# A recommender tower on one core: four batch tiles written out in place of a loop of three and a copy

## The chip, the core and the metric

The kernel runs on one core of a Trainium2 chip. The core has five engines with their own instruction streams: TensorE (PE, with its weight loads as PEld), VectorE (DVE), ScalarE (ACT), GpSimd (POOL) and SyncE (SP). They meet only at semaphores. The metric is device time in microseconds, the median of several runs.

## What is computed

For 512 rows of 32 ids each, 32 table lookups give an embedding of 32 fields by 32 columns. Two layers of a compressed interaction network follow, and then a small multi-layer head. Cut to what matters:

```python
e = jnp.stack([tbl_h[ids[:, h]] for h in range(32)], axis=1)   # 512 x 32 x 32
x0 = prev = e
for W in (filter_0, filter_1):                                 # 128 features each
    z = jnp.einsum('bhd,bmd->bhmd', x0, prev).reshape(b, h * m, d)
    prev = jax.nn.relu(jnp.einsum('bpd,pn->bnd', z, W[0]))
    outs.append(prev)
z = jnp.sum(jnp.concatenate(outs, axis=1), axis=-1)            # 512 x 256
h = jnp.concatenate([z, dense_ctx], axis=1)
h = jnp.maximum(h @ W_top1 + b_top1, 0.0)
h = jnp.maximum(h @ W_top2 + b_top2, 0.0)
y = h @ W_top3
```

## The kernel before

The batch is cut into BT = 4 tiles of 128 rows. A tile has UPT = 8 units of J = 4 columns, so there are 32 units. Each unit is STEPS = 32 steps; a step is one column (of 4) and one group of HB = 4 fields (of 8). Nothing schedules the work: each engine's program is written by hand as a stream, and the steps at which side jobs are slipped in stand in constants (AT_PRODUCT, AT_LAYER1, AT_HI5, AT_FINISH and so on).

**TensorE.** In each step it makes y_ps = cur x f1 for one column and four fields, as three matmuls (lines 392 to 394: the high part by the high part, the high by the low, the low by the high), into one of YB = 6 PSUM banks. Ahead of them it waits until the bank has been emptied (lines 385 and 387: semaphore macs or scaled_done), and at step 0 for hi_done and lo_done (lines 380 and 381). At steps 7, 9, 11, 13 and 18 it slips in layer 1 of the next unit (line 342, line 345 for the last part) from the products z.

**ScalarE and VectorE.** They empty the banks in turn: ScalarE multiplies a bank by x into the tile scaled (line 522), VectorE multiplies and adds into it (line 674). At steps 2, 5 and 8 VectorE makes the products of layer 1 for the next unit (lines 555 and 551), at step 30 it adds the finished sums of the unit before (line 598, or 595 for the first unit of a tile). ScalarE also makes the copies and casts, and in unit 6 of each tile but the last it permutes the freshly gathered rows.

**GpSimd.** For each unit and each pair of columns it adds up the rows of scaled in a tree of three instructions (line 299; 4.6, 2.4 and 1.3 us) and a last one (line 305). Between the pairs it issues the gathers of the next tile's rows (line 277), 8 in unit 0 and 6 in each of units 1 to 4, in each tile but the last.

**SyncE.** It spreads each unit's transposed x over a_rows and b_rows, in a loop of its own over the units, which the change leaves alone.

**The loop.** The programs of TensorE, VectorE, ScalarE and GpSimd each call batch_tiles with their body(t, last). batch_tiles runs the body in a hardware loop for t = 0, 1, 2 and then writes it out once more with t = 3. In the loop t lives in a register, so each wait for a value that depends on t is preceded by an instruction that computes that value, and each pass ends with a compare and a branch on each of the four engines. In the copy for t = 3 the values are constants.

Of the kernel before, what the change touches and what calls it, by code (L numbers as in the profile page):

```python
# [7 lines left out]
BT = BATCH // P  # L8
# [66 lines left out]
def tower(nc, ids, tables, w1a, w1b, w1s, f1, eye, dense_t, wt1, bt1, wt2, bt2, wt3, out):  # L75
# [3 lines left out]
    with ctx:  # L79
# [122 lines left out]
        block = ctx.enter_context(nc.Block())  # L202

        def batch_tiles(engine, body):
            with engine.Fori(0, BT - 1) as t:
                body(t, False)
            body(BT - 1, True)

        def turn(copy, c):

# [64 lines left out]
        def _(pool):  # L275
# [32 lines left out]
            def body(t, last):  # L308
                h = 0
                for u in range(UPT):  # L310
# [4 lines left out]
                    for pair in range(2):  # L315
                        add_up(unit, u, pair, t + 1 if u == 0 and pair == 0 and not last else None,
                               tiles=1 if last and u == UPT - 1 and pair == 1 else 2)
                        if not last:
                            for _ in range(GATHERS[u] // 2):
                                gather(h, ids_next)  # L320
                                h += 1

            batch_tiles(pool, body)

        @block.tensor
        def _(pe):
# [40 lines left out]
            def body(t, last):  # L367
                for u in range(UPT):
                    unit = t * UPT + u
                    look, look2 = not (last and u == UPT - 1), not (last and u >= UPT - 2)  # L370
                    for q in range(STEPS):
# [22 lines left out]
                        nc.tensor.matmul(bank, lo, f1_hi[:, cols], start=False, stop=True).then_inc(y_ready, 1)  # L394

            batch_tiles(pe, body)

            pe.wait_ge(mlp_in, 16 * 5)
# [45 lines left out]
        def _(act):  # L444
# [45 lines left out]
            def body(t, last):  # L490
                for u in range(UPT):
                    unit = t * UPT + u
                    look, look2 = not (last and u == UPT - 1), not (last and u >= UPT - 2)
                    for q in range(STEPS):
# [25 lines left out]
                        for r in range(HB):  # L520
# [3 lines left out]
                            if (r + 1) % (HB // SUMS) == 0:  # L524
                                mul.then_inc(scaled_done, 1)

            batch_tiles(act, body)

            for part, (lo_t, hi_t) in enumerate(Z2_PARTS):
# [200 lines left out]
```

## Time and profile before

| | us |
|---|---|
| median of 3 timed runs (913.89 to 914.46) | 913.92 |
| the profiled execution | 915.7 |
| its span, first to last instruction | 913.9 |
| PE busy (93% of the span) | 852.8 |
| DVE busy (84%) | 763.3 |
| POOL busy (77%) | 705.9 |
| ACT busy (71%) | 652.1 |

Times in the rows count from the start of the span. The main part runs from 57.20, the first y_ps matmul, to about 890; the first y_ps matmuls of tiles 1, 2 and 3 are at 267.55, 478.20 and 687.68. A busy PE is not PE at its peak, so the argument goes by the length of units and by idle time, not by busy shares. Idle time in brackets is that of the engine just ahead of the instruction, with what ended it; "issue" means that the profile shows nothing that the engine waited for.

### The profile page before, as it was taken

How to read it: one execution, taken by the hardware profiler on the slowest of the kernel's cores; microseconds unless marked ns; L12 is line 12 of the kernel's file. 1: busy time of each engine (PE TensorE's matmuls, PEld its weight loads, DVE VectorE, ACT ScalarE, POOL GpSimd, SP SyncE). 2: the span in 40 equal slices, each digit the busy share in tenths (PEclk: the TensorE clock that was granted, in tenths of full speed). 3: DMA queues.
4: the chain of work that ended last, by engine and by line, in shares of the span. 5: the costliest groups of instructions: out<-in, count | busy, mean ns of one | idle time of the engine just before them, and what ended most of it. 6: DMA issues, size and time to landing. Idle time of an engine off the chain costs nothing.

```text
span 913.9 us, 16731 instructions
## 1 busy us (share of the span) xinstructions
PE 852.8 (93%) x3467; PEld 646.0 (71%) x3467; DVE 763.3 (84%) x2299; ACT 652.1 (71%) x2202; POOL 705.9 (77%) x394
## 2 busy tenths in 40 slices
PE   0089999999989999999989999999999999999997
PEld 0067777777777777777767777777777777777783
DVE  1179888899988888999877898998888988988883
ACT  2067777777777777778767777877777777787782
POOL 6717899998776999999675899799876677766781
PEclk9999999999999999999999999999999999999999
DMA  6023322122322212233230223323212222222000
GB/s 192 12 76 79 80 70 56 48 72 74 76 79 78 56 46 71 72 80 78 76 79 19 69 73 80 80 79 80 62 39 57 70 76 76 76 75 75 2 1 0
DMA packets 47763, 60.24 MB, mean 66 GB/s; under 512 B 11433, under 2 KB 22185, under 8 KB 47658
## 3 DMA queue, kind: packets, MB, share of 16 engines
q1 hardware_dynamic: 43562, 56.99, 23.0%
q0 software_dynamic: 4096, 2.11, 1.5%
q8 instruction: 35, 0.57, 0.3%
q14 instruction: 70, 0.57, 0.2%
HBM read 54.99 MB, written 4.07 MB: 65 GB/s over the span
## 4 chain that ended last, share of the span: by engine, by line
PE 86%; DVE 5%; issue 4%; POOL 3%; ACT 1%; DMA 0%; DVEq 0%; ACTq 0%
PE y_ps L392 24%; PE y_ps L394 24%; PE y_ps L393 23%; PE cur_ps L342 12%; POOL rows L277 3%; DVE scaled L674 3%; DVE z L555 1%; PE y_ps L434 1%; PE cur_ps L345 1%; DVE sums L682 0%; DVE z L598 0%; PE y_ps L353 0%; PE a_ps L332 0%; DMA rows<-tbl,ids_all 0%; DMA ids_all<-ids 0%
## 5 line engine op out<-in xcount | busy, mean ns | idle before, releaser
L522 ACT ACTIVATE scaled<-y_ps,x 128x128 f32<-128x128 f32 x2048 | 585.6, 374 | 163.5 <-PE y_ps L394 160.5
L674 DVE SCALAR_TENSOR_TENSOR scaled<-y_ps,x,scaled 128x128 f32<-128x128 f32 x2048 | 564.9, 342 | 91.7 <-PE y_ps L394 87.8
L299 POOL TENSOR_TENSOR scaled<-scaled 128x2048 f32<-128x2048 f32 (+2 forms) x192 | 532.0, 2771 | 125.8 <-DVE scaled L674 66.7
L392 PE MATMUL y_ps<-f_hi,cur_hi 128*128 128x512 f32 x1024 | 453.4, 443 | 6.5 <-issue 4.9
L394 PE MATMUL y_ps<-f_hi,cur_lo 128*128 128x512 f32 x1024 | 400.7, 391 | 0.0
L393 PE MATMUL y_ps<-f_lo,cur_hi 128*128 128x512 f32 x1024 | 400.1, 391 | 0.0
L392 PEld LDWEIGHTS y_ps<-f_hi,cur_hi 128*128 128x128 f32 x1024 | 192.7, 188 | 76.9 <-DVE scaled L674 29.4
L393 PEld LDWEIGHTS y_ps<-f_lo,cur_hi 128*128 128x128 f32 x1024 | 192.9, 188 | 64.9 <-issue 29.8
L394 PEld LDWEIGHTS y_ps<-f_hi,cur_lo 128*128 128x128 f32 x1024 | 192.5, 188 | 41.5
L342 PE MATMUL cur_ps<-z,f 128*128 128x512 f32 x256 | 131.6, 597 | 3.3 <-DVE z L555 3.2
L277 POOL DMA_INDIRECT rows<-tbl,ids_next x96 | 91.3, 951 | 27.1 <-issue 20.5
L555 DVE TENSOR_TENSOR z<-a_ps,b_rows 128x1024 f32<-128x1024 f32 x62 | 75.0, 1210 | 0.0
L342 PEld LDWEIGHTS cur_ps<-z,f 128*128 128x128 f32 x256 | 47.0, 189 | 19.1 <-DVE z L555 7.8
L305 POOL TENSOR_TENSOR sums<-scaled 128x256 f32<-128x256 f32 x64 | 46.9, 732 | 11.4 <-POOL scaled L299 5.8
L353 PE MATMUL a_ps<-ident,scaled 128*128 128x128 f32 x4 | 1.1, 427 | 46.2 <-ACT scaled L214 46.2
L277 POOL DMA_INDIRECT rows<-tbl,ids_all x32 | 30.7, 960 | 12.1 <-issue 9.4
L457 ACT CAST zp<-a_ps 128x512 fp32r<-128x512 f32 x32 | 18.8, 586 | 29.3 <-DVE a_ps L551 26.7
L353 PEld LDWEIGHTS a_ps<-ident,scaled 128*128 128x128 f32 x4 | 0.7, 216 | 46.2 <-issue 46.2
L598 DVE SCALAR_TENSOR_TENSOR z<-sums,z 128x512 f32<-128x512 f32 x29 | 32.2, 1110 | 0.1
L569 DVE TENSOR_TENSOR zp<-a_ps,zp 64x512 fp32r<-64x512 f32 x32 | 22.2, 695 | 1.6 <-ACT zp L457 0.7
L574 DVE SCALAR_TENSOR_TENSOR cur_lo<-cur_ps,cur_hi 128x512 fp32r<-128x512 f32 x32 | 21.8, 680 | 2.1 <-ACT cur_hi L461 2.1
L453 ACT COPY a_ps<-a_rows 128x512 f32<-128x512 f32 x31 | 19.0, 614 | 4.8 <-issue 4.8
(61 smaller groups left out, 204.3 us busy)
## 6 DMA issues: line engine op xcount, KB each, us to landing
b_rows<-xt_dram SPq DMA_DIRECT2D x248, 128.0 KB
a_rows<-xt_dram SPq DMA_DIRECT2D x124, 64.0 KB, 1.9
b_rows<-xt_dram SPq DMA_DIRECT2D x124, 64.0 KB
xt_dram<-xt SPq DMA_DIRECT2D x62, 64.0 KB
rows<-tbl,ids_next POOLq DMA_INDIRECT x96
wt_sb<-wt SPq DMA_DIRECT2D x2, 512.0 KB, 8.3
rows<-tbl,ids_all POOLq DMA_INDIRECT x32
scaled<-w1a SPq DMA_DIRECT2D x1, 256.0 KB, 3.2
```

What stands on the lines that cost most here:

```text
L277: pool.indirect_dma_start(out=rows[:, h, :], out_offset=None, in_=tables[h], in_offset=bass.IndirectOffsetOnAxis(ap=ids_tile[:, h:h + 1], ...
L299: nc.gpsimd.tensor_tensor(t[:, :, 0:half, :], t[:, :, 0:half, :], t[:, :, n - half:n, :], ALU.add).then_inc(pool_chain, 1)
L305: nc.gpsimd.tensor_tensor(sums[:, u % 2, 2 * pair:2 * pair + tiles, :], t[:, :, 0, :], t[:, :, 1, :], ALU.add).then_inc(sums_done, tiles)
L342: nc.tensor.matmul(cur_ps[:, :], f0[:, c, :], z[:, c, :], start=(c == 0), stop=False)
L392: nc.tensor.matmul(bank, hi, f1_hi[:, cols], start=True, stop=False)
L393: nc.tensor.matmul(bank, hi, f1_lo[:, cols], start=False, stop=False)
L394: nc.tensor.matmul(bank, lo, f1_hi[:, cols], start=False, stop=True).then_inc(y_ready, 1)
L522: mul = nc.scalar.mul(scaled[:, (u % 2) * J + j, row + r, :], y_ps[step % YB][:, r, :], x[:, u, j, h:h + 1])
L555: nc.vector.tensor_tensor(z[:, lo_c:hi_c, :], a, b_rows[:, lo_c:hi_c, :], ALU.mult).then_inc(products, 1)
L569: nc.vector.tensor_tensor(zp[half, :], a_ps[half, :], zp[half, :].bitcast(f32), ALU.subtract).then_inc(lo5_done, 1)
L598: nc.vector.scalar_tensor_tensor(z2[:, :, :], sums[:, parity, :, :], 0.0, z2[:, :, :], ALU.max, ALU.add).then_inc(finished, 1)
L674: nc.vector.scalar_tensor_tensor(a, y_ps[step % YB][:, r, :], x[:, u, j, h:h + 1], a, ALU.mult, ALU.add).then_inc(macs, 1)
```

## The change

batch_tiles loses its hardware loop. The body is written out four times on each of the four engines, with t a number:

```diff
         def batch_tiles(engine, body):
-            with engine.Fori(0, BT - 1) as t:
-                body(t, False)
-            body(BT - 1, True)
+            for t in range(BT):
+                body(t, t == BT - 1)
```

Every line below moves up by one. No instruction that computes or moves data is added, removed or put in another order. The register arithmetic of the loop goes (in one pass 272 such instructions on TensorE, 623 on VectorE, 161 on ScalarE, 79 on GpSimd), and so do the branches. The programs in memory become longer: TensorE's from 2,043 to 3,484 instructions as written, VectorE's from 1,994 to 2,942, ScalarE's from 1,343 to 2,368, GpSimd's from 339 to 519.

On TensorE, the end of the loop's pass and the start of the copy behind it, before the change (f_hi and f_lo are the parts of f1, cur_hi and cur_lo those of layer 1's result; what is waited for stands in brackets):

```order
L385 REGISTER_ALU
L392 MATMUL y_ps<-f_hi,cur_hi 128x512 [waits macs]
L393 MATMUL y_ps<-f_lo,cur_hi 128x512
L394 MATMUL y_ps<-f_hi,cur_lo 128x512
L205 REGISTER_ALU
L205 COMPARE_AND_BRANCH
L392 MATMUL y_ps<-f_hi,cur_hi 128x512 [waits scaled_done,lo_done,hi_done]
L393 MATMUL y_ps<-f_lo,cur_hi 128x512
L394 MATMUL y_ps<-f_hi,cur_lo 128x512
```

The same place after it, between the last step of tile 0 and the first of tile 1:

```order
L391 MATMUL y_ps<-f_hi,cur_hi 128x512 [waits macs]
L392 MATMUL y_ps<-f_lo,cur_hi 128x512
L393 MATMUL y_ps<-f_hi,cur_lo 128x512
L391 MATMUL y_ps<-f_hi,cur_hi 128x512 [waits scaled_done,lo_done,hi_done]
L392 MATMUL y_ps<-f_lo,cur_hi 128x512
L393 MATMUL y_ps<-f_hi,cur_lo 128x512
```

The two instructions of the loop and the register instruction are gone; the waits and the matmuls are the same.

On VectorE, around line 598 in the loop before the change (macs chains the multiply-adds of line 674, y_ready comes from TensorE):

```order
L672 REGISTER_ALU
L674 SCALAR_TENSOR_TENSOR scaled<-y_ps,x,scaled 128x128 [waits macs]
L591 ISA
L598 SCALAR_TENSOR_TENSOR z<-sums,z 128x512 [waits finished,sums_done]
L666 REGISTER_ALU
L672 REGISTER_ALU [waits y_ready]
L674 SCALAR_TENSOR_TENSOR scaled<-y_ps,x,scaled 128x128 [waits macs]
L672 REGISTER_ALU
L674 SCALAR_TENSOR_TENSOR scaled<-y_ps,x,scaled 128x128 [waits macs]
```

And after it:

```order
L673 SCALAR_TENSOR_TENSOR scaled<-y_ps,x,scaled 128x128 [waits macs] x3
L597 SCALAR_TENSOR_TENSOR z<-sums,z 128x512 [waits finished,sums_done]
L673 SCALAR_TENSOR_TENSOR scaled<-y_ps,x,scaled 128x128 [waits macs,y_ready]
L673 SCALAR_TENSOR_TENSOR scaled<-y_ps,x,scaled 128x128 [waits macs] x3
L673 SCALAR_TENSOR_TENSOR scaled<-y_ps,x,scaled 128x128 [waits y_ready,scaled_done]
```

The multiply-adds follow each other with nothing between them; line 598, now 597, stands at the same place among them.

On GpSimd, one pair of columns and the gathers behind it, in the loop before the change:

```order
L299 TENSOR_TENSOR scaled<-scaled 128x2x512 [waits pool_chain]
L302 REGISTER_ALU
L299 TENSOR_TENSOR scaled<-scaled 128x2x256 [waits pool_chain]
L302 REGISTER_ALU
L304 REGISTER_ALU [waits pool_chain]
L305 TENSOR_TENSOR sums<-scaled 128x256 [waits finished]
L277 DMA rows<-tbl,ids_next 128x32 x4
```

And after it:

```order
L298 TENSOR_TENSOR scaled<-scaled 128x2x512 [waits pool_chain]
L298 TENSOR_TENSOR scaled<-scaled 128x2x256 [waits pool_chain]
L304 TENSOR_TENSOR sums<-scaled 128x256 [waits finished,pool_chain]
L276 DMA rows<-tbl,ids_next 128x32 x4
```

Line 305, now 304, loses the two register instructions ahead of it; the gathers keep their place.

## Rows read from the trace of the kernel before

**Rows 1.** The page: its span, and the chain that ended last by engine

```profile
span 913.9 us, 16731 instructions
PE 86%; DVE 5%; issue 4%; POOL 3%; ACT 1%; DMA 0%; DVEq 0%; ACTq 0%
```

**Rows 2.** Busy time by unit: stretch and length, engines (instructions), clock, DMA share, GB/s

```profile
239.24:267.55 28.31, 26.01 (x108) 19.52 (x106) 25.11 (x80) 20.36 (x71) 18.80 (x9) 1.00 0.27 73
449.65:478.20 28.55, 25.96 (x108) 19.53 (x106) 25.10 (x80) 20.34 (x71) 19.08 (x9) 1.00 0.30 78
661.86:687.68 25.82, 25.82 (x107) 19.71 (x106) 23.44 (x76) 19.70 (x69) 18.09 (x8) 1.00 0.25 65
267.55:293.34 25.79, 25.79 (x106) 19.89 (x107) 20.95 (x67) 19.61 (x67) 17.68 (x10) 1.00 0.20 54
478.20:505.53 27.33, 27.33 (x106) 21.01 (x107) 21.05 (x67) 19.84 (x67) 17.37 (x10) 0.94 0.17 47
687.68:713.36 25.68, 25.68 (x108) 19.79 (x106) 22.82 (x73) 20.15 (x70) 18.09 (x8) 1.00 0.23 58
293.34:319.50 26.16, 25.96 (x107) 19.71 (x106) 23.60 (x74) 19.70 (x69) 23.68 (x15) 1.00 0.26 69
713.36:739.39 26.03, 25.92 (x107) 19.70 (x106) 23.61 (x73) 19.69 (x69) 18.08 (x8) 1.00 0.22 62
396.54:422.80 26.26, 25.96 (x107) 19.70 (x106) 23.86 (x73) 19.70 (x69) 24.03 (x15) 1.00 0.29 74
422.80:449.65 26.85, 26.29 (x107) 19.63 (x106) 24.30 (x70) 21.04 (x70) 21.93 (x11) 1.00 0.26 70
842.12:867.78 25.66, 25.66 (x107) 19.64 (x105) 22.84 (x69) 19.70 (x68) 18.08 (x8) 1.00 0.09 23
```

**Rows 3.** TensorE in order of time at the three tile seams: start, us, [idle before]

```profile
267.55 0.49 PE L392 MATMUL y_ps<-f_hi,cur_hi 128*128 128x512 f32 x1 [2.30 <-issue]
...
478.20 0.79 PE L392 MATMUL y_ps<-f_hi,cur_hi 128*128 128x512 f32 x1 [2.59 <-issue]
...
687.68 0.39 PE L392 MATMUL y_ps<-f_hi,cur_hi 128*128 128x512 f32 x1
```

**Rows 4.** Busy time and granted clock behind the second seam, columns as in rows 2

```profile
478.20:481.60 3.40, 3.40 (x8) 2.72 (x9) 0.44 (x2) 2.26 (x6) 3.40 (x1) 0.52 0.10 26
```

**Rows 5.** VectorE's multiply-adds by line, in tile 1 and in tile 3

```profile
L674 DVE SCALAR_TENSOR_TENSOR scaled<-y_ps,x,scaled 128x128 f32<-128x128 f32 x512 | 141.1, 341 | 22.9 <-PE y_ps L394 22.5
L674 DVE SCALAR_TENSOR_TENSOR scaled<-y_ps,x,scaled 128x128 f32<-128x128 f32 x511 | 141.4, 343 | 22.5 <-PE y_ps L394 19.9 <-ACT scaled L522 1.6 <-DVE scaled L674 0.2
```

**Rows 6.** GpSimd in order of time, pieces of tiles 1, 2 and 3

```profile
292.30 0.74 POOL L305 TENSOR_TENSOR sums<-scaled 128x256 f32<-128x256 f32 x1 [0.22 <-POOL scaled L299]
...
395.55 2.42 POOL L299 TENSOR_TENSOR scaled<-scaled 128x1024 f32<-128x1024 f32 x1
...
417.24 4.64 POOL L299 TENSOR_TENSOR scaled<-scaled 128x2048 f32<-128x2048 f32 x1
421.96 2.40 POOL L299 TENSOR_TENSOR scaled<-scaled 128x1024 f32<-128x1024 f32 x1
...
575.76 0.97 POOL L277 DMA_INDIRECT rows<-tbl,ids_next  x1 [2.69 <-issue]
...
813.85 1.30 POOL L299 TENSOR_TENSOR scaled<-scaled 128x512 f32<-128x512 f32 x1
815.28 0.73 POOL L305 TENSOR_TENSOR sums<-scaled 128x256 f32<-128x256 f32 x1
```

**Rows 7.** TensorE in order of time: the first layer-1 matmul of unit 6, tile 1

```profile
428.31 0.70 PE L342 MATMUL cur_ps<-z,f 128*128 128x512 f32 x1 [0.56 <-DVE z L555]
```

**Rows 8.** VectorE in order of time: line 598 in units 4 and 5 of tile 1, then tile 3

```profile
396.52 2.00 DVE L598 SCALAR_TENSOR_TENSOR z<-sums,z 128x512 f32<-128x512 f32 x1
...
422.78 2.13 DVE L598 SCALAR_TENSOR_TENSOR z<-sums,z 128x512 f32<-128x512 f32 x1
...
816.31 0.68 DVE L598 SCALAR_TENSOR_TENSOR z<-sums,z 128x512 f32<-128x512 f32 x1
```

## The prediction

> **What bounds the kernel now.** I read the chain of work that ended last first: PE carries 86% of it, DVE 5%, and 4% is "issue", time in which an engine waited for nothing the profile shows [rows 1]. So the end moves when PE stops less, and not when another engine gets faster. Then I cut the span at the first y_ps matmul of each unit and asked for PE's busy time in each window. A unit is 32 steps of three matmuls plus the layer-1 matmuls of the next unit. The floor is plain: the undisturbed seventh unit of the last tile takes 25.66 us with PE busy for all of it [rows 2]. I call the tiles 0 to 3 and the units of a tile 0 to 7; tiles 0 to 2 run in the loop, tile 3 is the copy behind it. That copy is already what the change makes of every tile, so its units are the model for the others, apart from what only tiles 0 to 2 do (32 gathers on GpSimd and one early permute on ScalarE).
>
> Against the floor, four things stand out in [rows 2]. Unit 7 of tiles 0 and 1 takes 28.31 and 28.55 us, that of tile 2, which falls out of the loop, 25.82. Unit 0 of tile 2 takes 27.33, that of tile 1 25.79, that of tile 3 25.68. Unit 1 takes 26.16 in the loop and 26.03 behind it. Units 5 and 6 take 26.26 and 26.85 in the loop; behind it unit 6 is at the floor.
>
> **The jumps back.** At both jumps PE stands idle before the first matmul of the next tile, 2.30 and 2.59 us, ended by "issue" [rows 3]. The same matmul, with the same three waits, follows without idle time at 687.68, where the loop falls through [rows 3]. So the data was there, and it is the jump that costs, on PE's own sequencer. The other three engines jump too, but PE is late by itself, so their jumps lie beside it. Written out, the seam between tiles 0 and 1 is the seam that the trace shows at 687.68. The terms are 28.31 - 25.82 = 2.49 and 28.55 - 25.82 = 2.73, in sum 5.22 us. The first matmul after a pause also lasts 0.49 in place of 0.39 [rows 3], which is the 25.79 - 25.68 = 0.11 of unit 0 of tile 1.
>
> **The clock behind the second jump.** In the 3.40 us after 478.20 the granted clock is 0.52, which is the lower level, 1.2 GHz, for nearly all of it [rows 4]. PE did nothing for 2.59 us before that; after the first jump, at 2.30 us, the clock stayed. Unit 0 of tile 2 pays 27.33 - 25.68 = 1.65 us for it. Without the pause I expect no fall at this place. That makes 5.22 + 0.11 + 1.65 = 6.98 us.
>
> **The register arithmetic.** In the loop each wait that depends on the tile has its value computed by a REGISTER_ALU ahead of it; written out, the value is a constant. On PE and ScalarE this is hidden: units at the floor exist in both forms. On VectorE the multiply-adds take 341 ns in the loop and 343 ns behind it [rows 5], and the idle time before them is waiting for PE in both, so I cost it at nothing; its cover is the execution of the instruction before, and VectorE has idle time to spare. Two small traces of it are left. Unit 1 is 0.13 us longer in the loop; three tiles make 0.4 us. It could also be the gathers' doing (GpSimd is busy 23.68 us of that unit in the loop, 18.08 behind it [rows 2]), so its bounds are 0 and 0.4; I take 0.4, since tile 3 runs the very code that VectorE gets there. And on GpSimd, line 305 of a tile's first half follows line 299 after 0.22 us in the loop and after 815.28 - 813.85 - 1.30 = 0.13 behind it [rows 6]. That is 0.08 to 0.09 us for each unit, and it adds up, because GpSimd runs without a pause through units 1 to 5 of the tiles with gathers.
>
> **Units 5 and 6.** This is the term I know least. PE waits in unit 6 for 0.56 us at its first layer-1 matmul, for the product of line 555 [rows 7]. VectorE is late with that product because line 598 just ahead of it, 0.68 us when alone (816.31), took 2.00 and 2.13 us [rows 8]. Both times line 598 ended 0.55 us after GpSimd's line 299 ended: 395.55 + 2.42 = 397.97 against 396.52 + 2.00 = 398.52, and 421.96 + 2.40 = 424.36 against 424.91 [rows 6, 8]. So it stands behind the GpSimd instruction that was running when it came. In tile 3 there are no gathers, GpSimd is ahead, and line 598 is free. The change leaves the gathers in, so the meeting stays. What moves is the phase: GpSimd gains up to 5 times 0.08 us by unit 5, but line 598 also comes some 0.2 us earlier, by the 0.11 and 0.13 us that units 0 and 1 lose less. The net is a tenth or two for each of the two waits. Bounds: nothing is gained, or the meeting goes altogether, which gives (26.26 - 25.66) + (26.85 - 25.66) + (25.82 - 25.66) = 1.95 us a tile and 5.85 us in all. I take 0.35 us a tile, 1.05 us, near the lower end, since the nearest row, the 0.08 us, is small against meetings of 1.3 us.
>
> **The sum.** 6.98 + 0.4 + 1.05 = 8.43 us. The profiled execution took 915.7 us, 1.8 us beyond its span of 913.9, so 907.3 us. The median of the timed runs is 913.92, 1.8 us under the profiled execution; 1.65 of these are what the lower clock cost, so the timed runs may well have been without it. Then they have only 6.78 to lose, and end at 907.1. If they had it too, they end at 905.5. I say 907.3. Everything around the tiles, the prologue and the last layers, is the same work and is left as it is.
>
> **Rivals.** *The meeting goes away.* GpSimd's phase shifts by just enough that line 598 falls between two of its instructions in units 3 to 5. For it: 2.00 us of meeting at 396.52 need only 1.3 us of shift to end. Against it: both engines move the same way, and GpSimd's own gain is 0.08 us a unit. The time is 915.7 - 6.98 - 0.4 - 5.85 = 902.5 us.
>
> *The jump is not what costs.* If the 2.30 and 2.59 us belonged to something that stays, straight-line code that must be fetched as well, or a wait that the profile doesn't name, only the 0.4 us would go: 915.3 against the profiled execution, no difference against the median. For it: the profile says "issue" and not "branch". Against it: the seam at 687.68. The Trainium skill bears on this: "Advanced Engine Details and Errata", section "Control Flow Timing", puts a compare-and-branch at about 108 ns; by that figure two jumps would give back 0.22 us and the time would be an estimated 915.5. The trace's 2.30 and 2.59 us of idle time speak against taking that figure for the whole price of a jump back.
>
> *GpSimd falls behind.* It is slower that way. Its loop body is short and ran three times; written out, all of it is new to the engine each time. At 575.76 it stood idle 2.69 us for "issue" [rows 6]. If such a stop came in each tile and put line 598 against the start of the 4.64 us instruction (417.24, [rows 6]) in place of the 2.4 us one, line 598 would take 4.64 + 0.55 = 5.19 us, 4.5 more than alone. VectorE's slack covers about 0.7 of that (the 1.32 us more at 396.52 cost unit 5 only 26.26 - 25.66 = 0.60), so 3.8 us are left for each of two units, 7.6 in place of the present 0.60 + 1.19 = 1.8 a tile: 17.4 more, 915.7 - 7.4 + 17.4 = 925.7 us. It decides from 2.5 us a tile on, where it eats the 7.4 us that the jumps and unit 1 give. Against it: tile 3, straight code too, shows no such stop.
>
> **How the numbers follow.** Forecast 0.75, its own range 904.8 (the timed runs had the lower clock and units 5 and 6 gain a little more) to 909.3 (nothing from unit 1 and from units 5 and 6, 908.7, and 0.6 for part of a stretch at the lower clock elsewhere). The meeting gone 0.14, the jump innocent 0.06, GpSimd behind 0.05. A measurement here tells about 0.2%, 1.8 us, from no change. Faster is 0.75 + 0.14 = 0.89, same 0.06, slower 0.05. The range for 8 in 10 goes from 903.5, to take in part of the first rival, to 909.3.
>
> **What would show it.** Right: no idle time ended by "issue" before the matmuls at the tile seams, unit 7 of every tile at 25.7 to 25.9 us, the clock at 1.00 through tile 2, unit 1 at 26.03 in all tiles, units 5 and 6 of tiles 0 to 2 still at 26.0 to 26.8, with line 598 (597 in the new text) between 0.7 and 2.1 us. Wrong: idle time on PE for "issue" inside the tiles, a new "issue" stop on GpSimd in each tile, or unit times of the second half that grow.

## The result, and the profile after

The kernel with all four tiles written out takes 903.21 us (median of four runs, 902.78 to 903.35). The kernel before, on the same chip, took 914.19 (913.89 to 914.91). The ratio is 0.9872, with an interval of 0.9854 to 0.989. That is faster, as forecast, by more than forecast: 907.3 us was predicted, and the range ended at 903.5, 0.3 us above the measured time.

The page of the profiled execution of after (903.08 us, of which 901.3 are its span), to be held against [rows 1]:

```profile
span 901.3 us, 13715 instructions
PE 85%; DVE 8%; POOL 3%; issue 2%; ACT 1%; DMA 0%
```

"Issue" has gone from 4% of the chain to 2%. The windows of after, cut at the first y_ps matmul of a unit as in [rows 2], columns as there. First unit 7 of tiles 0, 1 and 2, then unit 0 of tiles 1 and 2, unit 1 of tile 1, and units 5 and 6 of tile 1:

```profile
238.60:264.42 25.82, 25.82 (x107) 19.71 (x106) 23.45 (x76) 19.74 (x69) 18.06 (x8) 1.00 0.24 67
445.64:471.46 25.82, 25.82 (x108) 19.71 (x106) 23.45 (x76) 19.74 (x69) 18.06 (x8) 1.00 0.23 60
652.76:678.88 26.12, 25.93 (x107) 19.71 (x106) 23.74 (x77) 19.74 (x69) 18.07 (x8) 1.00 0.26 72
264.42:290.10 25.68, 25.68 (x108) 19.79 (x106) 22.74 (x72) 20.20 (x70) 18.47 (x10) 1.00 0.26 67
471.46:497.13 25.67, 25.67 (x107) 19.79 (x106) 22.73 (x72) 20.24 (x70) 18.48 (x10) 1.00 0.27 72
290.10:316.14 26.04, 25.92 (x107) 19.71 (x106) 23.63 (x73) 19.75 (x69) 23.57 (x15) 1.00 0.25 64
393.24:419.32 26.08, 25.94 (x108) 19.71 (x106) 23.70 (x72) 19.75 (x69) 23.96 (x15) 1.00 0.27 70
419.32:445.64 26.32, 26.02 (x108) 19.64 (x106) 23.95 (x70) 21.07 (x70) 21.69 (x11) 1.00 0.28 70
```

The first number behind the stretch is its length, the second PE's busy time. The 28.31 and 28.55 us of before are 25.82 and 25.82, and the clock behind the second seam is 1.00 in place of 0.94. TensorE in order of time at the first two seams has no idle time in brackets any more (compare [rows 3]):

```profile
264.42 0.39 PE L391 MATMUL y_ps<-f_hi,cur_hi 128*128 128x512 f32 x1
...
471.46 0.39 PE L391 MATMUL y_ps<-f_hi,cur_hi 128*128 128x512 f32 x1
```

Where all the time went is told by three larger windows. Of before, tiles 0 to 2, tile 3, and what comes behind the first matmul of the last step:

```profile
57.20:687.68 630.48, 622.37 (x2544) 474.54 (x2545) 559.81 (x1707) 477.64 (x1635) 520.70 (x287) 1.00 0.26 69
687.68:888.86 201.18, 201.07 (x836) 155.73 (x834) 178.35 (x563) 156.46 (x539) 144.06 (x64) 1.00 0.21 55
888.86:913.86 25.00, 20.22 (x56) 9.28 (x54) 9.88 (x11) 6.14 (x13) 5.69 (x5) 0.93 0.00 0
```

And of after:

```profile
56.98:678.88 621.90, 619.73 (x2544) 473.61 (x2545) 558.82 (x1707) 478.34 (x1635) 520.90 (x287) 1.00 0.27 69
678.88:880.08 201.20, 201.09 (x835) 155.75 (x834) 178.40 (x562) 156.76 (x539) 143.96 (x64) 1.00 0.21 55
880.08:901.26 21.18, 18.46 (x56) 8.70 (x54) 7.76 (x11) 6.15 (x13) 5.93 (x5) 1.00 0.00 0
```

Tiles 0 to 2 gained 630.48 - 621.90 = 8.58 us, where the prediction's sum says 8.43. Tile 3 is unchanged (201.18 and 201.20). The first matmul comes 0.22 us earlier. And the last layers take 21.18 us in place of 25.00: 3.82 us which the prediction put at nothing. Together that is 12.6 us, the difference of the spans (913.9 - 901.3). The medians differ by 10.98 us only; the 1.6 us between them are, by an estimate, one fall of TensorE's clock: the profiled execution of before has two, at 478.20 and in the last layers.

**What happened in the last layers.** When the last step's first matmul starts, GpSimd still has the last columns to add up and VectorE has line 598 (597 in after) to do for the unit before. The two come at nearly the same moment. Both engines of before in order of time, and TensorE's matmul that waits for the reduced sums:

```profile
889.41 2.35 POOL L299 TENSOR_TENSOR scaled<-scaled 128x1024 f32<-128x1024 f32 x1
...
889.46 2.86 DVE L598 SCALAR_TENSOR_TENSOR z<-sums,z 128x512 f32<-128x512 f32 x1
...
899.03 0.33 PE L408 MATMUL a_ps<-ident,z_all 128*128 128x128 f32 x1 [2.04 <-DVE z_all L603]
```

And of after:

```profile
880.65 0.68 DVE L597 SCALAR_TENSOR_TENSOR z<-sums,z 128x512 f32<-128x512 f32 x1
...
880.66 2.89 POOL L298 TENSOR_TENSOR scaled<-scaled 128x1024 f32<-128x1024 f32 x1
...
888.14 0.33 PE L407 MATMUL a_ps<-ident,z_all 128*128 128x128 f32 x1
```

In before GpSimd was ahead by 0.05 us, and line 598 took 2.86 us: it ended 0.56 us after GpSimd's instruction. In after the recorded starts are 0.01 us apart, line 597 took its 0.68 us, and GpSimd's instruction took 2.89 us in place of 2.35. So one of the two stands behind the other, though neither waits there for a semaphore of the other: that the engines meet only at semaphores, as said at the start, is not the whole of it. A difference of 0.01 us tells no order, however: with one jump (below) the profile has GpSimd at 885.92 and VectorE at 885.93, and VectorE still took its 0.68 us. VectorE's way to the end is the late one here, so the first order costs PE a pause of 2.04 us and the second costs nothing. The Trainium skill, "SBUF — State Buffer", section "SBUF: two separate sides", says that a VectorE instruction with two SBUF inputs, as line 598 is, and a GpSimd instruction that reads SBUF contend for a shared pair of ports as for an exclusive lock, which whoever starts first holds for its whole instruction; the four durations above agree.

The pause had a second price. Behind it the granted clock of before was at the lower level, 1.2 GHz, for 3.41 us (the window below, columns as in [rows 2]), and the matmuls of line 434 took 8.80 us on the chain, where those of line 433 take 7.11 in after:

```profile
901.33:904.74 3.41, 3.41 (x5) 1.35 (x5) 0.00 (x0) 1.32 (x3) 0.00 (x0) 0.50 0.00 0
```

So of the 3.82 us some 2.1 are the order of two instructions, and 1.69 the clock.

### The profile page after: what moved, and what is told of

It is laid out like the page before. It is cut to its first block, busy times and chain, and to the rows that moved or that the text cites. A ratio compares the mean times of both kernels' runs of the same rounds, so it can differ in the third digit from the quotient of the medians.

```text
span 901.3 us, 13715 instructions
## 1 busy us (share of the span) xinstructions
PE 847.8 (94%) x3467; PEld 644.0 (71%) x3467; DVE 760.1 (84%) x2299; ACT 653.1 (72%) x2202; POOL 706.5 (78%) x394
## 4 chain that ended last, share of the span: by engine, by line
PE 85%; DVE 8%; POOL 3%; issue 2%; ACT 1%; DMA 0%
PE y_ps L393 23%; PE y_ps L391 23%; PE y_ps L392 23%; PE cur_ps L341 13%; DVE scaled L673 5%; POOL rows L276 3%; DVE z L597 1%; DVE z L554 1%; PE cur_ps L344 1%; PE y_ps L433 1%; DVE cur_lo L573 1%; DVE z L583 0%; PE y_ps L416 0%; PE a_ps L331 0%; PE y_ps L424 0%
## 5 line engine op out<-in xcount | busy, mean ns | idle before, releaser
L597 DVE SCALAR_TENSOR_TENSOR z<-sums,z 128x512 f32<-128x512 f32 x29 | 29.8, 1029 | 0.1
L633 DVE TENSOR_TENSOR f_lo<-scaled,f_hi 128x4096 fp32r<-128x4096 f32 x1 | 4.4, 4425 | 21.4 <-POOL sums L283 21.4
```

Source lines behind the costliest of these rows:

```text
L597: nc.vector.scalar_tensor_tensor(z2[:, :, :], sums[:, parity, :, :], 0.0, z2[:, :, :], ALU.max, ALU.add).then_inc(finished, 1)
```

## Experiments

TensorE's clock falls in some executions of the kernel before and not in others, none to three times, so that runs of that kernel beside the experiments spread from 911.8 to 918.3 us (median of the first 23: 915.5). Ratios are against these; where two versions are compared with each other, it is by their own profiles.

### The last meeting decided the other way

*In the kernel before*, GpSimd is made to wait with its last columns until VectorE has done line 598:

```diff
             def add_up(unit, u, pair, staged=None, tiles=2):
...
                 level = sum(len(x) for x in TREES[:pair])
+                if tiles == 1:
+                    pool.wait_ge(finished, unit + 2)
```

> The kernel before, with one wait more: GpSimd's last sum (the last pair of the last unit) starts only when VectorE's line 598 of that unit is done. Theory of the race (in the kernel before, GpSimd's line 299 came 0.04 us ahead of line 598 in the last unit, line 598 took 2.86 us in place of 0.68, the last layers started 2.2 us later and TensorE's clock fell in them, 1.7 us): 914.2 - 3.9 = 910.3 us, or 912.0 if the clock falls all the same. Rival, that the 3.8 us which the end of the program gained come from the straight-line code: no change, 914.2.

Measured: 913.2 us (911.84 to 914.21, ten runs), ratio 0.9975 (0.9961 to 0.9989). The time misses the forecast, which started from 914.2 where the median of before beside it is 915.5; the mechanism came as expected. The two engines in order of time:

```profile
891.47 0.69 DVE L600 SCALAR_TENSOR_TENSOR z<-sums,z 128x512 f32<-128x512 f32 x1
...
892.33 2.37 POOL L301 TENSOR_TENSOR scaled<-scaled 128x1024 f32<-128x1024 f32 x1 [0.84 <-ACT scaled L524]
```

The window of the last layers, columns as in [rows 2]:

```profile
890.87:912.36 21.49, 18.53 (x56) 8.70 (x54) 7.80 (x11) 6.14 (x13) 5.44 (x5) 1.00 0.00 0
```

The last layers take 21.49 us, close to after's 21.18, in a kernel that still has its loops, and the clock there is 1.00. The medians differ by 2.3 us, about the size of the order alone. In the profile the last layers give back 3.5 us, and the clock falls behind both jumps (unit 0 of tiles 1 and 2 takes 27.40 and 27.42 us).

*In the kernel after*, an extra instruction on VectorE makes it arrive second:

```diff
+        spare = sb("spare", [P, FEATS])
...
                         if q == AT_FINISH:
+                            if last and u == UPT - 1:
+                                nc.vector.memset(spare[:, :], 0.0)
                             finish(unit - 1, (u + 1) % 2, (u - 1) % UPT)
```

> The changed kernel, with one small memset of 128x128 on VectorE ahead of line 597 of the last unit, so that GpSimd's line 298 comes first there. Theory of the race: line 597 takes 2.5 to 2.9 us, the end comes 2.2 us later and with the fall of the clock 3.9 us: 903.2 + 3.9 = 907.1 (905.5 without the fall). Rival, that the straight-line code made the end shorter: 903.4, the memset alone.

Measured: 906.13 us (905.38 to 907.24, four runs), ratio 0.9902 (0.9873 to 0.9932). The two engines in order of time:

```profile
880.51 2.36 POOL L299 TENSOR_TENSOR scaled<-scaled 128x1024 f32<-128x1024 f32 x1
...
880.65 2.77 DVE L598 SCALAR_TENSOR_TENSOR z<-sums,z 128x512 f32<-128x512 f32 x1
```

The windows of the last layers, and of the stretch behind PE's pause in them:

```profile
879.95:904.32 24.37, 19.76 (x56) 9.78 (x54) 9.91 (x12) 6.14 (x13) 5.70 (x5) 0.93 0.00 0
890.52:893.93 3.41, 3.10 (x10) 2.55 (x11) 0.00 (x0) 2.52 (x5) 0.00 (x0) 0.50 0.00 0
```

Losing the meeting costs the written-out kernel about 2 us in the runs where the clock stayed (905.38 and 905.66 against the medians 903.21 and 903.66 of after) and about 3.5 in the two where it fell. Both runs together show the mechanism: the 3.82 us belong to who comes first in the last unit, with or without loops.

*After again*, with the loop variable under another name, asks whether after's order holds from one set of runs to the next:

```diff
-            for t in range(BT):
-                body(t, t == BT - 1)
+            for tile in range(BT):
+                body(tile, tile == BT - 1)
```

> The changed kernel once more, beside the others of this call. 903 us, the granted clock 1.0 in every execution, and no execution over 904.5: the kernel before spreads over 6 us by the number of clock falls behind its pauses, and this one has no pause of over 2 us for them.

Measured: 903.66 us (902.53 to 904.47, four runs), ratio 0.987 (0.9854 to 0.9887). Its time is after's again, and no run reaches the 905.4 us of a lost meeting. In its profile both engines start at 880.32, and line 597 takes its 0.68 us.

### Which engine's jump costs

Each kernel here is the one before with some engines written out and the others in their loops. batch_tiles takes a switch:

```diff
-        def batch_tiles(engine, body):
+        def batch_tiles(engine, body, written=False):
+            if written:
+                for t in range(BT):
+                    body(t, t == BT - 1)
+                return
             with engine.Fori(0, BT - 1) as t:
                 body(t, False)
             body(BT - 1, True)
```

*TensorE alone* written out:

```diff
-            batch_tiles(pe, body)
+            batch_tiles(pe, body, written=True)
```

> TensorE's program written out, the other three still in their loops. Theory (the jump is paid on TensorE, the others' jumps lie beside it): the two pauses of TensorE go, 5.3 us, and the others' pauses of 2.3 to 2.6 us are covered by the six banks, up to about 1 us at each seam: 907 to 910 us with the last unit's race lost as before, 903 to 906 if it is won. Rival (the slowest of four jumps is paid, whoever makes it): 913 to 914.

Measured: 914.25 us (913.09 to 916.23, ten runs), ratio 0.9995 (0.9979 to 1.0012): nothing. A miss for my theory, and close to its rival's 913 to 914. The chain at the first seam, in order of time (start, us, engine, line):

```profile
266.76 2.57 issue
...
270.57 1.22 DVE z L559
271.93 0.67 PE cur_ps L346
```

VectorE stands 2.57 us at its own jump. PE, which no longer stops there, meets the gap a few instructions later, at a bank and at the product of line 559:

```profile
269.83 0.50 PE L396 MATMUL y_ps<-f_hi,cur_hi 128*128 128x512 f32 x1 [0.52 <-ACT scaled L526]
...
271.93 1.10 PE L346 MATMUL cur_ps<-z,f 128*128 128x512 f32 x2 [1.15 <-DVE z L559]
```

Unit 0 of tiles 1 and 2 then takes 27.85 and 28.22 us, where it takes 25.68 in after. And in the last unit line 598 (602 in this text) came second again, by 0.05 us, and took 2.86 us.

*TensorE and VectorE* written out:

```diff
-            batch_tiles(pe, body)
+            batch_tiles(pe, body, written=True)
...
-            batch_tiles(dve, body)
+            batch_tiles(dve, body, written=True)
```

> TensorE and VectorE written out, ScalarE and GpSimd in their loops. With TensorE alone written out VectorE's jump (2.57 us of 'issue') came to the end of the chain at each seam and cost 2.0 to 2.4 us. Theory (each jump stands right behind the next): ScalarE's jump is now what TensorE waits for, 1 to 2.2 us at each seam, by the copy of line 453 that the product of line 555 needs: 905 to 908 us with the last unit's race won. Rival (ScalarE's jump is covered by the banks): 903 to 904.

Measured: 908.53 us (906.7 to 910.96, four runs), ratio 0.992 (0.9899 to 0.9941). Now ScalarE's pause is the one that comes into the way. ScalarE at the first seam, in order of time:

```profile
268.13 0.59 ACT L457 COPY a_ps<-a_rows 128x512 f32<-128x512 f32 x1 [2.38 <-issue]
```

PE waits 0.90 us for line 559 in its turn. Against after, unit 0 is 1.95 us longer in tile 1 (27.63 us), and 3.77 in tile 2 (29.44), where the clock fell as well. Tiles 0 to 2 together take 629.22 us, with TensorE alone written out 628.61 and in after 621.90: what this kernel gains over TensorE alone it gains in the last unit, where the meeting is won and the last layers take 21.16 us.

*TensorE, VectorE and ScalarE* written out, GpSimd's loop left:

```diff
-            batch_tiles(act, body)
+            batch_tiles(act, body, written=True)
```

(with the two edits above)

> TensorE, VectorE and ScalarE written out, GpSimd still in its loop. Theory (GpSimd's jump lies in slack, its register arithmetic moves only the phase): 903 to 904 us. Rival (GpSimd's jump is paid as VectorE's is when TensorE alone is written out): 906 to 908.

Measured: 903.91 us (903.4 to 904.91, four runs), ratio 0.9879 (0.9863 to 0.9896), which can't be told from after's 0.9872. Tiles 0 to 2 take 622.81 us. GpSimd's jump lies in its slack.

*The other three* written out, TensorE's loop left:

```diff
-            batch_tiles(pool, body)
+            batch_tiles(pool, body, written=True)
...
-            batch_tiles(act, body)
+            batch_tiles(act, body, written=True)
...
-            batch_tiles(dve, body)
+            batch_tiles(dve, body, written=True)
```

> VectorE, ScalarE and GpSimd written out, TensorE still in its loop. Theory: TensorE keeps its two pauses of 2.3 to 2.6 us, only the 0.4 us of unit 1 and 1 us of units 5 and 6 go: 912.5 to 913.5 us with the last unit's race lost, 909 if it is won. Rival (any jump that goes helps): 907 to 910 with the two seams shorter than 2.5 us.

Measured: 909.1 us (907.66 to 912.08, eight runs), ratio 0.9941 (0.9923 to 0.9958). The meeting in the last unit is won, and PE's pauses stay, as TensorE in order of time shows at the first two seams:

```profile
266.98 0.49 PE L396 MATMUL y_ps<-f_hi,cur_hi 128*128 128x512 f32 x1 [2.43 <-issue]
...
475.88 0.49 PE L396 MATMUL y_ps<-f_hi,cur_hi 128*128 128x512 f32 x1 [1.53 <-issue]
```

The rival's terms are met as well: 909.1 lies within its 907 to 910, and both pauses are under 2.5 us. Most of the gain, though, lies elsewhere than at the seams: the last layers take 21.14 us in place of 25.00, and unit 0 of tile 2 takes 25.82 in place of 27.33, since the clock did not fall. The first pause is no shorter than in before (2.43 and 2.30); the second is, by 1.1 us, and the next experiment says what is known of that.

*One jump in place of two* on every engine:

```diff
-            with engine.Fori(0, BT - 1) as t:
+            with engine.Fori(0, BT - 2) as t:
                 body(t, False)
+            body(BT - 2, False)
             body(BT - 1, True)
```

> The loop runs tiles 0 and 1, tiles 2 and 3 are written out behind it: one jump back in place of two. Theory (each jump costs 2.5 to 2.7 us and now and then a fall of the clock, 1.7 us): 2.6 to 4.3 us less than the kernel before with the last unit's race lost, 911 to 913 us; 907 to 909 if it is won. Rival (the price lies in having a loop at all, its registers): no more than 1 us less.

Measured: 907.38 us (906.84 to 908.39, four runs), ratio 0.9912 (0.9895 to 0.993). The meeting in the last unit is won (the last layers take 21.13 us), and the time lies in the range forecast for that. One pause is left, at the seam that still jumps (TensorE in order of time):

```profile
269.24 0.49 PE L393 MATMUL y_ps<-f_hi,cur_hi 128*128 128x512 f32 x1 [2.79 <-issue]
...
477.12 0.39 PE L393 MATMUL y_ps<-f_hi,cur_hi 128*128 128x512 f32 x1
```

So the pause belongs to the jump: unit 7 of tile 1 takes 25.79 us here, where it took 28.55. TensorE's program in after has no jump, and no idle time ended by "issue" stands before its matmuls at a seam. The Trainium skill, "Runtime: NRT & Kernel Launch", section "Instruction fetch mechanics", says that a taken branch to a target outside the fetched window has to wait for a fetch; the pauses of 1.5 to 2.8 us on three engines agree with that, and the page gives no figure to hold against them.

The traces show the fetch itself. Packets of instructions come on two DMA queues, q8 and q14. On q8 (number of packets, MB, share) before and after have, in their pages:

```profile
q8 instruction: 35, 0.57, 0.3%
q8 instruction: 27, 0.44, 0.2%
```

With TensorE's loop left alone it is 35 as well, with TensorE alone written out 27, so this queue goes with TensorE's program. In after a packet comes about every 30 us, and PE has no idle time for "issue" in the four tiles: straight code is fetched too, without a pause. At a jump one comes out of turn. With only TensorE looping, the DMA view of 263.6 to 267.0, PE's first pause, has

```profile
q8 instruction: 1, 0.02, 2.8%
```

It starts at 263.71, and the first matmul follows 3.27 us later. At the other jumps of TensorE profiled here a packet on q8 starts 2.7 to 3.4 us ahead of that matmul, and there is none at the seams without a jump. The short pause of 1.53 us fits: there the packet started at 473.16, 0.80 us ahead of the last matmul of the tile, where at the same seam of before it started 0.05 us behind it. That PE waits for this packet is read from the order of events; no run moved the fetch by itself.

### The meetings inside the tiles

The waits of PE in units 5 and 6 were still there in after, with 1.83 and 1.99 us for line 597. The second, from VectorE in order of time, tile 1:

```profile
419.20 1.99 DVE L597 SCALAR_TENSOR_TENSOR z<-sums,z 128x512 f32<-128x512 f32 x1
```

Two kernels moved line 597 (598) from step 30 to step 25, farther ahead of the products that it delays:

```diff
-AT_FINISH = 30
+AT_FINISH = 25
```

*In after:*

> The changed kernel with line 597 (and the reduction behind it) at step 25 in place of 30, away from the product at step 2 of the next unit. Theory (TensorE waits at step 6 because VectorE comes late from line 597): the meetings with GpSimd stay, 0.7 to 2.1 us each, but the waits of step 6 go in units 1, 5, 6 and 7, 0.35 x 4 + 0.1 + 1.4 + 0.9 + 0.1 + 1.4 = 5.3 us: 898 us. Rival (the wait at step 6 is the transfer's or ScalarE's): 903.

Measured: 915.93 us (915.04 to 917.74, ten runs), ratio 1.001 (1.0 to 1.0019). A clear miss: 12 us slower than after. The view of waits (waiter, releaser: us in all, times, longest) has a new leader:

```profile
PE y_ps L391 <- DVE scaled L673: 10.1, 18, 2.6
```

One of its cases in order of time, on GpSimd, VectorE and TensorE:

```profile
576.44 4.59 POOL L298 TENSOR_TENSOR scaled<-scaled 128x2048 f32<-128x2048 f32 x1
...
577.30 4.28 DVE L597 SCALAR_TENSOR_TENSOR z<-sums,z 128x512 f32<-128x512 f32 x1
...
582.68 0.50 PE L391 MATMUL y_ps<-f_hi,cur_hi 128*128 128x512 f32 x1 [2.57 <-DVE scaled L673]
```

At step 25 line 597 meets GpSimd in nearly all units, and VectorE has no idle time there that could absorb it: PE waits for banks instead.

*In before:*

> The kernel before with line 598 at step 25. Theory: the waits of step 6 go (some 6.7 us) and the last unit's race can't come up (2.2 us and a clock fall less): 904 to 907 us. Against the changed kernel with the same move (expected 898), what is left is the two jumps alone, 5.3 us and their clock falls of 1.7 us each: 5 to 9 us. Rival, that the race and the meetings were part of the loop's price: a difference of under 4.

Measured: 927.26 us (925.57 to 928.61, four runs), ratio 1.0137 (1.012 to 1.0154). A miss too, for the same reason (10.0 us of waits for line 674), with the jumps on top of it, in the view of waits:

```profile
PE y_ps L392 <- issue: 6.9, 2, 3.5
```

A jump here costs PE 3.5 us. Written out against looped is 11.3 us in this pair, more than the 5 to 9 that were forecast for the jumps alone, though neither kernel loses the last meeting (line 597 or 598 at step 25 is done before GpSimd's last columns). In the two profiles it is 9.9 us: 6.9 are the two pauses, which were put at 5.3, and the clock fell behind both (0.51 and 0.52 in the 3.40 us from 270.71 and from 485.52).

VectorE does have idle time in after: some 2.75 us of a unit at steps 12 to 22, waiting for PE. So line 597 was moved into it: it runs at step 13 and adds up the sums of the unit two back, which takes four buffers for sums in place of two. The last unit needs a second line 597 for the unit one back, at step 18:

```diff
-AT_FINISH = 30
+AT_FINISH = 13
...
-        sums = sb("sums", [P, 2, J, FEATS])
+        sums = sb("sums", [P, 4, J, FEATS])
...
-                if pair == 0:
-                    pool.wait_ge(finished, unit + 1)
-                nc.gpsimd.tensor_tensor(sums[:, u % 2, 2 * pair:2 * pair + tiles, :], t[:, :, 0, :], t[:, :, 1, :],
+                if pair == 0 and unit >= 4:
+                    pool.wait_ge(finished, unit - 1)
+                nc.gpsimd.tensor_tensor(sums[:, u % 4, 2 * pair:2 * pair + tiles, :], t[:, :, 0, :], t[:, :, 1, :],
...
+            dve.sem_inc(finished, 1)
+            dve.sem_inc(z2_reduced, 1)
...
-                        if q == AT_FINISH:
-                            finish(unit - 1, (u + 1) % 2, (u - 1) % UPT)
-                            if u == 0:
-                                reduce_z2(unit - 1, t)
+                        if q == AT_FINISH and unit >= 2:
+                            finish(unit - 2, (unit - 2) % 4, (u - 2) % UPT)
+                            if u == 1:
+                                reduce_z2(unit - 2, t)
+                        if q == 18 and last and u == UPT - 1:
+                            finish(unit - 1, (unit - 1) % 4, (u - 1) % UPT)
```

> The changed kernel with four buffers for the sums in place of two; line 597 adds up the sums of two units ago, at step 13, where VectorE has idle time up to step 22 (0.2 to 1.05 us ahead of each of its steps 12 to 22, 2.75 us in all), and in the last unit once more at step 18. Theory of the meetings (line 597 has to stand where VectorE has time to be late): line 597 takes 0.7 to 2.1 us as before, neither step 6 nor step 30 waits any more, 5.2 us go: 898 us, 0.982 to 0.984 of the kernel before. Rival (a late line 597 stops TensorE wherever it stands): 903 or more.

Measured: 902.09 us (901.15 to 902.56, four runs), ratio 0.9853 (0.9836 to 0.9871). Half a miss. Tiles 0 to 2 have PE busy for all of their length, but the last unit lost most of it again: line 597's extra turn met the long GpSimd instruction, PE stood, and the clock fell. The windows of tiles 0 to 2 and of the last unit:

```profile
57.73:674.61 616.88, 616.88 (x2544) 474.61 (x2545) 559.05 (x1704) 478.21 (x1635) 521.61 (x287) 1.00 0.26 70
854.33:880.18 25.85, 23.45 (x97) 18.90 (x95) 23.72 (x70) 18.05 (x64) 21.49 (x10) 0.93 0.00 1
```

The two engines in order of time in that unit:

```profile
867.65 4.60 POOL L298 TENSOR_TENSOR scaled<-scaled 128x2048 f32<-128x2048 f32 x1 [1.62 <-DVE scaled L677]
...
868.46 4.34 DVE L597 SCALAR_TENSOR_TENSOR z<-sums,z 128x512 f32<-128x512 f32 x1
```

GpSimd begins that instruction at 867.65, and line 597 came 0.8 us later. So the extra turn goes four steps up:

```diff
-                        if q == 18 and last and u == UPT - 1:
+                        if q == 14 and last and u == UPT - 1:
```

> As two_back, with the additional line 597 of the last unit at step 14 in place of 18, in the 1.6 us in which GpSimd stood idle there (866.04 to 867.65), since at step 18 it met GpSimd's 4.6 us instruction, took 4.34 us, and the clock fell behind TensorE's wait. Theory: 902.1 - 2.2 - 1.7 = 898 us or a little less, the last unit at 21.8 us as in the changed kernel. Rival (the wait in the last unit has another cause): 901 to 902.

Measured: 899.52 us (898.75 to 899.8, four runs), ratio 0.9833 (0.9813 to 0.9853). This beats both kernels, by 14.8 and 3.7 us. The windows of tiles 0 to 2, tile 3 and the last layers:

```profile
57.36:674.17 616.81, 616.81 (x2544) 474.69 (x2545) 559.08 (x1704) 478.11 (x1635) 521.50 (x287) 1.00 0.27 70
674.17:875.47 201.30, 201.30 (x837) 156.20 (x836) 180.64 (x565) 156.81 (x540) 143.53 (x63) 1.00 0.21 55
875.47:897.10 21.63, 18.07 (x54) 8.32 (x52) 6.79 (x8) 5.89 (x13) 6.31 (x6) 1.00 0.00 0
```

PE has no idle time left in the four tiles.

## Why the prediction was right, and where it was not

**The jumps (5.22 us): right.** Unit 7 of tiles 0 and 1 came out at 25.82 us, the very number taken from the copy behind the loop. With one jump in place of two, unit 7 of the tile that no longer jumps takes 25.79 us, so each jump pays for its own seam. But one sentence was wrong in its reach: "The other three engines jump too, but PE is late by itself, so their jumps lie beside it." They lie beside it only as long as PE jumps. With TensorE alone written out, VectorE's 2.57 us came into the chain and nothing was gained; with VectorE written out too, ScalarE's 2.38 us did. It did no harm to the number, since the change takes all of them.

**The clock behind the second jump (1.65 us): right.** The clock is 1.00 through tile 2, and unit 0 there takes 25.67 us. My guess that the timed runs "may well have been without it" was neither confirmed nor refuted: the kernel before has the fall in some executions, and the clocks of the timed runs are not on record. Either way the measured 903.21 us lies under the 907.1 and 905.5 that I gave for the two cases.

**Unit 1 and unit 0 (0.4 and 0.11 us): right.** Unit 1 is 26.04, 26.04 and 26.05 us in tiles 0 to 2 of after, 0.11 to 0.12 us less. The gathers do not cause it, as they are still there.

**Units 5 and 6 (1.05 us): the mechanism right, the size in part by luck.** The meeting stayed and its phase moved: line 597 takes 1.83 and 1.99 us in tile 1 where line 598 took 2.00 and 2.13, the tenth or two that I expected. But units 5 and 6 of tile 1 are 0.18 and 0.53 us shorter, and those of the three tiles together 1.75 us, more than my 1.05. In unit 6 of tile 1 the eight multiply-adds behind line 597 take 2.15 us, where they took 2.29, which I had put at nothing; why is not shown. Against it, unit 7 of tile 2 gave 0.30 back (26.12 for 25.82, outside the 25.7 to 25.9 that I had named as a sign of being right), and units 2 to 4 some 0.2. What is left of the 8.58 us once the three terms above and unit 1's 0.35 are out is 1.2 us for all of these, near 1.05 because they offset each other. The rival in which the meeting goes away didn't come about by phase; it took a rearrangement (899.52 us).

**The step that failed** is the last sentence of the sum: "Everything around the tiles, the prologue and the last layers, is the same work and is left as it is." It is the same work, but line 598 meets GpSimd in the last unit as well, and there the order turned round: 3.82 us, of which 1.69 through the clock. I had found this very mechanism in units 5 and 6, with its duration, and gave it no price in the one unit where VectorE, and not PE, is last. The rows were there: line 598 at 889.46, 0.05 us behind GpSimd, and PE's 2.04 us in front of line 408. A rival "the last meeting turns round" would have stood at 907.3 - 3.8 = 903.5 us, and a range round it would have held the result. Against the measured 903.08 us of the profiled execution the remaining 0.4 us are the earlier first matmul (0.22) and the tiles (8.58 for 8.43).

**The rivals that fell.** The jump was what cost: without it the pauses are gone, though straight code is fetched as well (27 packets on q8). GpSimd did not fall behind: its pause of 2.7 us before one gather is in after too, once and not once in each tile (GpSimd in order of time):

```profile
567.13 0.97 POOL L276 DMA_INDIRECT rows<-tbl,ids_next  x1 [2.68 <-issue]
```

**What stays open** is why VectorE came earlier. Counted from the start of the last step's first matmul, line 598 starts after 889.46 - 888.86 = 0.60 us in before and after 880.65 - 880.08 = 0.57 in after, and GpSimd after 0.55 and 0.58. The three profiled kernels in which VectorE loops through tiles 0 to 2 (before, before with GpSimd's wait, TensorE alone) show 0.60; those with VectorE written out or with one jump, and this place otherwise untouched, 0.56 or 0.57, with GpSimd after 0.55 to 0.58. The code at that place is the same in all of them, copies of tile 3 with constants. In before and in TensorE alone, the profile shows one packet of instructions being fetched in that microsecond, and none in after or in the kernel with TensorE alone looped. But with TensorE and VectorE written out there is one as well (at 887.69, before both engines start at 888.20), and VectorE still kept its 0.68 us, so such a packet alone does not decide it. No experiment here moved a fetch without moving the code.

## What to carry to other kernels

When engines run their loops side by side, take the jump out of every engine that has less slack than its pause: writing out the busiest alone gave nothing here, and one whose slack covers it (GpSimd here) can keep its loop. Wherever VectorE and GpSimd come within a tenth of a microsecond of each other, treat the order as undecided and put the other order's price into the range, above all at the end of the program, where nothing absorbs it. A side job goes where its engine is idle and far ahead of whoever needs it; between two tight places, an earlier step alone can be worse.

## What the runs showed of the hardware

- A jump back costs an engine some 1.5 to 3.5 us: on TensorE 2.30 and 2.59 in before, 2.43 and 1.53 with TensorE alone looped, 2.79 with one jump, 3.42 and 3.46 with line 598 at step 25; 2.57 on VectorE; 2.38 on ScalarE. At each of TensorE's a packet of its instructions starts 2.7 to 3.4 us ahead of the next matmul.
- PE's pauses are sometimes, and not always, followed by a stretch at 1.2 GHz, the lower of the clock's two levels, and their length does not tell which: behind 2.04 and 2.59 us in before the granted clock fell (0.50 in the 3.41 us from 901.33, 0.52 in the 3.40 from 478.20; 1.69 and 1.65 us lost), behind 2.30 there, 2.79 with one jump and 2.57 with line 597 at step 25 of after it did not. By the mean clock of its runs, before has none to three such falls in an execution (an estimate), and its times spread over 6.5 us, while the four runs of after lie within 0.6 and those of after again within 1.9, all at a mean clock of 1.00.
- VectorE's line 597 doesn't end before a GpSimd instruction that began ahead of it: in the four cases shown above it ended 0.55 or 0.56 us behind it, its 0.68 us becoming up to 4.34. A GpSimd instruction that comes second loses only about 0.5 us (2.89 for 2.35). To lose is dear for the engine with the short instruction and cheap for the other.
- GpSimd's stop of 2.68 us before one gather stands at the same gather in before (2.69) and in after, at different times and in a looped and a straight program. In after no packet of instructions is fetched in it. What it is was not found.
